# Four attention layers on one core: the softmax maxima move into the score products' contraction, and three small results are placed anew in PSUM

## What was changed

The turned maxima are no longer kept as a tile of their own. ScalarE writes them, repeated for every head of the unit, into rows 96 to 112 of the stacked queries: a row of ones and 16 rows of high and low parts. The stacked keys carry constants in the same rows that pick one head's pair, so a second score product contracts over 113 rows and needs no selecting product behind it. The maxima of unit n+1 are turned behind the outputs of unit n-2, before the second lot of side work of unit n, instead of at the start of unit n+1. The weighted values have a PSUM bank to themselves; turned outputs and turned maxima share the other, and the division of unit n-2 waits for the copy of the maxima of unit n+1. Weighted values now precede the turned outputs on TensorE. The masked layer's first products contract over its 48 rows of parts alone.

```diff
-        m_rows = sb("m_rows", [128, 2, 128], BF16)
-        select = sb("select", [128, 8, 128], BF16)
...
-        def att_bank(key):
-            return ps_d[att_use_of[key] % 2]
+        outputs_place, maxima_place = ps_d[0][:, 0:256], ps_d[0][:, 256:320].bitcast(BF16)
+        values_place = ps_d[1][:, 0:256]
...
                 def turn_maxima(n):
                     pe.wait_ge(m_ready.sem, m_ready.at(n))
-                    d = att_take(("MT", n))
-                    nc.tensor.transpose(d[:, 0:64].bitcast(BF16), m_parts[:, n % 2, :], ident_b[:]).then_inc(
+                    if n >= 1 and not is_masked(n - 1):
+                        pe.wait_ge(mt_out.sem, mt_out.at(n - 1))
+                    if n >= 4:
+                        pe.wait_ge(ot_out.sem, ot_out.at(n - 4))
+                    nc.tensor.transpose(maxima_place, m_parts[:, n % 2, :], ident_b[:]).then_inc(
                         *mt_full.rise(n))
...
-                            nc.tensor.matmul(to, k_stack(i)[0:ROWS, k, (h0 + u) // layer.group, cut],
-                                             q_stack(i)[0:ROWS, h0 + u, cut], start=True, stop=False)
-                            last = nc.tensor.matmul(to, select[:, u, :], m_rows[:, n % 2, :], start=False, stop=True)
+                            last = nc.tensor.matmul(to, k_stack(i)[0:MAX_ROWS, k, h0 + u, cut],
+                                                    q_stack(i)[0:MAX_ROWS, h0 + u, cut])
...
                 def turn_outputs(n):
                     pe.wait_ge(pv_out.sem, pv_out.at(n))
-                    d = att_take(("OT", n))
+                    if n >= 1:
+                        pe.wait_ge(ot_out.sem, ot_out.at(n - 1))
+                    if n + 2 < N and not is_masked(n + 2):
+                        pe.wait_ge(mt_out.sem, mt_out.at(n + 2))
+                    d = outputs_place
...
                 for n in range(N + 2):
-                    if n < N and not is_masked(n):
-                        turn_maxima(n)
                     if n + 1 < N:
                         for f in range(2):
                             scores_for_maxima(n + 1, f)
...
+                    if 1 <= n <= N:
+                        weighted_values(n - 1)
                     if n >= 2:
                         turn_outputs(n - 2)
-                    if 1 <= n <= N:
-                        weighted_values(n - 1)
+                    if n + 1 < N and not is_masked(n + 1):
+                        turn_maxima(n + 1)
                     if n < N:
                         for key in beside[n, 1]:
                             side_step(key)
...
+                def keep_maxima(n):
+                    act.wait_ge(mt_full.sem, mt_full.at(n))
+                    i, b, h0 = units[n]
+                    U, rows_n = layer_of(i).unit, MAX_ROWS - PR
+                    of = maxima_place[0:rows_n, :]
+                    nc.scalar.activation(q_stack(i)[PR:MAX_ROWS, h0:h0 + U, b * T:b * T + T],
+                                         of.unsqueeze(1).broadcast_to([rows_n, U, T]), ACT.Copy).then_inc(
+                        *mt_out.rise(n))
...
                 for n in range(N + 1):
-                    if n < N and not is_masked(n):
-                        act.wait_ge(mt_full.sem, mt_full.at(n))
-                        nc.scalar.activation(m_rows[:, n % 2, :], att_bank(("MT", n))[:, 0:64].bitcast(BF16),
-                                             ACT.Copy).then_inc(*mt_out.rise(n))
...
                     if is_masked(n + 1):
                         maxima_less_scores(n + 1)
+                    elif n + 1 < N:
+                        keep_maxima(n + 1)
                     if n < N:
                         for key in beside[n, 1]:
                             side_step(key)
...
                 def divide(n):
-                    dve.wait_ge(ot_full.sem, ot_full.at(n))
-                    d = att_bank(("OT", n))[:, 0:U * 32].rearrange("p (h e) -> p h e", e=32)
+                    if n + 3 < N and not is_masked(n + 3):
+                        dve.wait_ge(mt_out.sem, mt_out.at(n + 3))
+                    else:
+                        dve.wait_ge(ot_full.sem, ot_full.at(n))
+                    d = outputs_place[:, 0:U * 32].rearrange("p (h e) -> p h e", e=32)
...
+                def pick_maxima(s, first, sem, step):
+                    to = stacks[s][PR:MAX_ROWS, first * GT:(first + 16) * GT].rearrange("p (o h t) -> p o h t", o=2,
+                                                                                      t=GT)
+                    hi, lo = (ident[PR:MAX_ROWS, PR + c:PR + c + 8].unsqueeze(1).unsqueeze(3).broadcast_to(
+                        [MAX_ROWS - PR, 2, 8, GT]) for c in (1, 9))
+                    nc.vector.tensor_tensor(out=to, in0=hi, in1=lo, op=ALU.add).then_inc(sem, step)
...
-                            nc.vector.memset(stacks[s][PR:PR + 1, 40 * GT:48 * GT], 0.0).then_inc(
-                                *bias_cleared.rise(s))
-                    if n == first_unit[12]:
+                            pick_maxima(s, 32, *bias_cleared.rise(s))
+                    if n == 1:
+                        pick_maxima(1, 16, *cleared.rise("k1"))
+                    if n == first_unit[13]:
                         scale_query_bias(LAYERS[2])
```

More of the change, by code:

```diff
@@ L22 @@
 PR = 96
-ROWS = 97
+ROWS, MAX_ROWS = 97, 113
 Q_SLOTS = ((0, 0, 3), (0, 3, 2), (0, 5, 1))
@@ L300, in is_masked @@
             return 0 <= n < N and layer_of(units[n][0]).float_mask
[L302 to L307, removed]
         halves = [(n, f) for n in range(N) for f in range(2)]
@@ L349, in xattn_program @@
         const_ready = signal("const_ready")
-        const_ready.plan(["eye_b", "select", "mask_f", "count", "bias0", "bias1", "inverse", "ok", "factors"])
+        const_ready.plan(["eye_b", "mask_f", "count", "bias0", "bias1", "inverse", "ok", "factors"])
         cleared = signal("cleared")
@@ L353, in xattn_program @@
         values_cleared.plan(range(2))
-        cleared.plan(["no_max", "k0", "k1", "one0", "one1"])
+        cleared.plan(["no_max", "m_one", "one0", "one1", "k0", "k1"])
         tanh_ready = signal("tanh_ready")
@@ L640, in stack_keys @@
                             sp.wait_ge(bias_stored.sem, bias_stored.at("ok"))
+                        if i < 2:
+                            sp.wait_ge(cleared.sem, cleared.at(f"k{i}"))
                         row = bias_dram[1 if layer.key_tiles == 2 else 0, g * GT:(g + 1) * GT]
@@ L860, in side_step @@
                             last.then_inc(*s_full.rise(key))
[L862 to L868, removed]
                 def scores_for_maxima(n, f):
@@ L879, in scores_for_maxima @@
                         if i < 2:
-                            pe.wait_ge(cleared.sem, cleared.at("one1"))
+                            pe.wait_ge(cleared.sem, cleared.at(f"k{i}"))
                     if n >= 1:
                         pe.wait_ge(a_out.sem, a_out.at((n - 1, f)))
+                    rows_n = 6 * layer.head if layer.float_mask else ROWS
                     for j in range(U // 2):
@@ L885, in scores_for_maxima @@
                         last = nc.tensor.matmul(
-                            ps_a[f][:, j * KT * T:(j + 1) * KT * T], q_stack(i)[0:ROWS, h, cut],
-                            k_stack(i)[0:ROWS, :, h // layer.group, cut] if KT == 2 else
-                            k_stack(i)[0:ROWS, 0, h // layer.group, cut])
+                            ps_a[f][:, j * KT * T:(j + 1) * KT * T], q_stack(i)[0:rows_n, h, cut],
+                            k_stack(i)[0:rows_n, :, h // layer.group, cut] if KT == 2 else
+                            k_stack(i)[0:rows_n, 0, h // layer.group, cut])
                     last.then_inc(*a_full.rise((n, f)))
@@ L931, in weighted_values @@
                     pe.wait_ge(b_out.sem, b_out.at((n, 1)))
-                    d = att_take(("PV", n))
+                    if n >= 1:
+                        pe.wait_ge(pv_out.sem, pv_out.at(n - 1))
+                    d = values_place
                     for k in range(KT):
@@ L954, in _ @@
                     scores_for_maxima(0, f)
-                pe.wait_ge(const_ready.sem, const_ready.at("select"))
+                turn_maxima(0)
                 for n in range(N + 2):
-                    if n < N and not is_masked(n):
-                        turn_maxima(n)
                     if n + 1 < N:
@@ L1142, in _ @@
                 act.wait_ge(*last_low(LAYERS[0], ("o",)))
+                keep_maxima(0)
                 for n in range(N + 1):
-                    if n < N and not is_masked(n):
-                        act.wait_ge(mt_full.sem, mt_full.at(n))
-                        nc.scalar.activation(m_rows[:, n % 2, :], att_bank(("MT", n))[:, 0:64].bitcast(BF16),
-                                             ACT.Copy).then_inc(*mt_out.rise(n))
                     if n < N:
@@ L1163, in _ @@
                         width = layer_of(units[n - 1][0]).unit * 32
```

(14 more changed lines are left out.)

## The program it belongs to

```python
def attention(q, k, v, key_bias):            # per sequence and head
    s = einsum("qd,kd->qk", q, k) * scale + key_bias
    p = exp(s - s.max(-1, keepdims=True))
    return (p @ v) / p.sum(-1, keepdims=True)

x = layer0(x, ctx)          # 16 heads of 16, MLP
x = layer1(x, ctx, mask)    # 32 heads of 8, float mask
x = layer2(ctx, x, mask)    # 16 heads of 16, keys from both, MLP
x = layer3(x, ctx, mask)    # 16 heads of 16, gated residual
```

## The kernel as it stood

| stretch (us of the span) | layer | PE busy us | DVE | ACT | POOL | granted PE clock |
|---|---|---|---|---|---|---|
| 48 to 320 | 0 | 208.72 | 150.86 | 121.44 | 114.83 | 0.91 |
| 340 to 680 | 1 (masked) | 257.68 | 204.70 | 202.97 | 158.19 | 0.87 |
| 700 to 1060 | 2 | 300.90 | 224.44 | 169.62 | 117.04 | 0.95 |
| 1080 to 1240 | 3 | 138.92 | 106.03 | 76.19 | 51.65 | 0.97 |

### Its profile

The page is one execution under the profiler, slowest core; times in us unless marked ns, Lnnn a source line. Parts: engine busy times, 40 slices in busy tenths (PEclk is TensorE's granted clock), DMA queues, the critical chain, the costliest instruction groups (busy, mean ns, idle before and its releaser), DMA issues.

```text
span 1261.5 us, 29206 instructions
## 1 busy us (share of the span) xinstructions
PE 983.9 (78%) x10976; PEld 854.8 (68%) x10976; DVE 758.6 (60%) x2901; ACT 612.8 (49%) x1483; POOL 483.1 (38%) x437
## 2 busy tenths in 40 slices
PE   2666777778788967676687767888888988889987
PEld 2656767667777855565566656777777877778765
DVE  6564655554566756365576565666666666557764
ACT  2253445443476656465565333554544554454543
POOL 2263444443454545254353132332332433442320
PEclk9797999999999978787887887999999999989998
DMA  3973444453234325523533664352562434247771
GB/s 98 241 196 66 108 113 100 86 135 63 72 70 87 84 53 103 100 72 62 112 94 84 151 130 101 102 126 80 123 135 74 98 79 91 66 97 163 174 161 43
DMA packets 117546, 132.21 MB, mean 105 GB/s; under 512 B 15760, under 2 KB 103840, under 8 KB 111648
## 3 DMA queue, kind: packets, MB, share of 16 engines
q1 hardware_dynamic: 85440, 98.73, 34.7%
q10 hardware_dynamic: 31968, 31.61, 10.7%
HBM read 91.76 MB, written 38.54 MB: 103 GB/s over the span
## 4 chain that ended last, share of the span: by engine, by line
PE 53%; DVE 14%; ACT 11%; DMA 9%; issue 6%; POOL 5%; SPq 1%; ACTq 1%; DVEq 0%; POOLq 0%
PE ps_s L736 28%; DMA c_lo<-ct 6%; PE ps_d L937 6%; PE ps_b L908 4%; PE ps_b L919 3%; PE ps_b L910 3%; PE ps_a L885 3%; PE ps_s L750 3%; DVE m_neg L1376 3%; ACT parts L1052 2%; PE ps_d L947 2%; DVE t L1276 2%; ACT t L1068 2%; ACT t L999 2%; POOL w_big_lo L1494 2%
## 5 line engine op out<-in xcount | busy, mean ns | idle before, releaser
L1153 ACT ACTIVATE probs<-ps_b 128x512 f32<-128x512 f32 x384 | 212.3, 596 | 198.7 <-PE ps_b L910 129.3
L1376 DVE TENSOR_REDUCE m_neg<-ps_a 128x4 f32<-128x512 f32 (+1 forms) x256 | 164.2, 683 | 43.2 <-PE ps_a L885 43.1
L908 PE MATMUL ps_b<-stacks 97*128 97x128 bf16 x1024 | 143.9, 230 | 38.2 <-ACT m_rows L1146 38.0
L1511 POOL TENSOR_TENSOR parts<-t,parts 128x512 bf16<-128x512 f32 x72 | 82.7, 1148 | 229.6 <-DVE parts L1286 229.6
L885 PE MATMUL ps_a<-stacks 97*128 97x128 bf16 (+1 forms) x1280 | 123.9, 236 | 26.1 <-DVE m_neg L1366 21.7
L910 PE MATMUL ps_b<-m_rows,select 128*128 128x128 bf16 x1024 | 143.4, 229 | 0.0
L908 PEld LDWEIGHTS ps_b<-stacks 97*128 97x128 bf16 x1024 | 102.7, 103 | 52.4 <-ACT m_rows L1146 48.9
L937 PE MATMUL ps_d<-probs,values 128*32 128x128 f32 x3072 | 133.4, 295 | 0.0
L885 PEld LDWEIGHTS ps_a<-stacks 97*128 97x128 bf16 x1280 | 85.6, 100 | 41.5 <-DVE m_neg L1366 25.9
L1276 DVE SCALAR_TENSOR_TENSOR t<-ps_s,cols_L,parts 128x256 f32<-128x256 f32 (+1 forms) x104 | 45.8, 479 | 105.9 <-ACT parts L1052 105.9
L910 PEld LDWEIGHTS ps_b<-m_rows,select 128*128 128x128 bf16 x1024 | 105.8, 103 | 0.2
(11 more groups left out here) (180 smaller groups left out, 2927.8 us busy)
## 6 DMA issues: line engine op xcount, KB each, us to landing
q_parts<-parts SPq DMA_DIRECT2D x32, 384.0 KB, 2.8
k_parts<-parts SPq DMA_DIRECT2D x32, 384.0 KB, 2.7
stacks<-q_parts SPq DMA_DIRECT2D x32, 384.0 KB
stacks<-k_parts SPq DMA_DIRECT2D x96, 128.0 KB
stacks<-k_parts SPq DMA_DIRECT2D x32, 384.0 KB
stacks<-q_parts SPq DMA_DIRECT2D x32, 256.0 KB
x_in<-x_after ACTq DMA_DIRECT2D x24, 256.0 KB, 9.1
x_tok<-x_after ACTq DMA_DIRECT2D x24, 256.0 KB, 5.7
```

Of the source, the lines that this page charges most:

```text
L908: nc.tensor.matmul(to, k_stack(i)[0:ROWS, k, (h0 + u) // layer.group, cut], q_stack(i)[0:ROWS, h0 + u, cut], start=True, stop=False)
L1153: nc.scalar.activation(probs[:, (2 * n + f) % 4, :], ps_b[f][:], ACT.Exp, scale=-1.0 if is_masked(n) and f else 1.0).then_inc(*b_out.rise( ...
L1376: nc.vector.tensor_reduce(out=m_neg[:, p, f * (U // 2):(f + 1) * (U // 2)], in_=ps_a[f][:].rearrange("p (h k) -> p h k", h=U // 2), axis=A ...
L1511: nc.gpsimd.tensor_tensor(out=parts[n % 2][0:rows_n, 2, 0:tiles, :], in0=temp(key)[0:rows_n, 0:tiles, :], in1=parts[n % 2][0:rows_n, 1, 0: ...
```

## Forecast, written ahead of the run

No single engine full: a loop of TensorE (busiest, 53% of the chain of waits), VectorE and ScalarE with short waits. 1261 - 85 gross gain + 45 loss gives about 1221 us, range 1172 to 1268.

## On the chip

New time over old: 1.0259, so slower.

The changed kernel takes 1293.76 us (median of four runs, 1289.04 to 1295.97) against 1262.97 us before: a ratio of 1.0259, 95% interval 1.0215 to 1.0303. It is slower by 2.6%, some 33 us.

What follows compares the result with a forecast made beforehand.

Steps and rivals of the forecast that it cites:

- 60 us for 1024 products: Selecting products on TensorE, eight in each of 128 unmasked units: removing them saves 59 ns each, 0.47 us a unit, 60 us.
- 25 us of waits: TensorE's 38.0 us wait for the copied maxima and the turn's 29.4 us for the division: 25 us saved from both.
- The gross gain: In the unmasked units: 60 us of removed products plus 25 us of shorter waits, 85 us in all.
- The loss: 45 us of the gain lost to the division waiting for the wider copy and to larger VectorE fills at layer borders.
- the second wait: The turn of the maxima waiting for the division, 29.4 us: much should go, but it may return in another form.
- The rival: Maxima, turn, wide copy, division, side work loop through VectorE, longer than a unit: 90 us against 60, about 1290; slower 0.17.
- the prediction's own 0.75 us: ScalarE's wider copy of the maxima: 0.75 us more a unit at 1024 elements, 0.32 at 512 (layer 2), 68 us.
- The masked layer: The layer outside the 128 unmasked units (layers 0, 2 and 3): it hardly changes.

## Review

### Why the prediction was wrong

The forecast was 1221 us, a gain of 40: 85 us gross (60 us for 1024 products at the 59 ns between their starts, 25 us of waits for the copied maxima and the division) less 45 us for a copy eight (or four) times as wide, for a division that waits for it and for larger fills. The time went up by about 33 us instead. The gross gain is the step that failed: nothing of the 85 us came. The loss was sized fairly, some 30 us against 45.

**The main cause: two added costs of about 13 and 17 us, with nothing gained to set against them.** The new order and shared bank alone, with selecting products and narrow copy kept, took 1272.63 us, 1.04% slower than the kernel before. With the selecting products taken out as well, and the copy still at 128 elements, it was 1277.03 us, 1.24%. The wide copy on top of that is the changed kernel, 2.59%. So the new order cost about 13 us, the width about 17, and the products earned nothing. The split depends on which step is taken first: in the old order the width cost about 34 us, and the new order then added next to nothing (1.024 without it, 1.0259 with it).

**The removed products earned nothing.** With the copy narrow in both, the new order took 1272.63 us with the selecting products and 1277.03 us without; in the old order, 1258.44 us without them stands beside about 1262 us with them (ratio 0.9968). Issuing each second score product of the changed kernel twice, which puts 60 us of work back, took 1287.46 us, no more than the changed kernel itself. The prediction took the step between the starts of 1024 products as time on the path. The step was read rightly, and TensorE did lose that work (from first to last start the second score products of all units took 122.5 us before and 57.5 us after), but a unit does not end with its products. In the new order TensorE waits for VectorE's maxima at the turn, and the saved time went there: with the narrow copy that wait was 57.7 us with the selecting products and 93.5 us without, and doubling the products of the changed kernel took it from 98.5 back to 65.9 us. Where the waits do not give way, products count, though not in full: in the old order with the wide copy TensorE's waits for the copy and for the division stayed near (120 us, then 113), and the same doubling cost about 25 us (15 by the medians).

**The rest of the gain went into the clock.** The granted clock fell from 0.913 to 0.886 over the span and from 0.95 to 0.86 in 700 to 1060 us, so some 293 us were run at the lower of the two levels instead of 219, and a product that starts every 0.12 us at the higher starts every 0.21 us there. The 3216 products of the projections and the MLP, the same in all these kernels, were busy 453.5 us before and 474.2 us after; in the new order with the narrow copy they took 455.1 us with the selecting products and 482.7 us without. Those 28 us and the 36 us of longer wait at the turn come to about the 60 us; the split is an estimate from two traces. Eight empty products a unit, put where TensorE waits for the maxima, brought the clock to 0.915 and the time to 1282.21 us: about 14 us back for work that does nothing. The prediction left the clock out.

**The waits that were to go came back elsewhere.** The wait for the copied maxima fell from 38.0 to 15.7 us and the wait for the division at the turn from 29.4 to 0.7 us, but with the maxima turned ahead of the side work TensorE stood 98.5 us for them and VectorE 148.6 us for the copy. The prediction said that the second wait "may come back in another form" and still counted 25 us.

**The rival was right in its time, 1290 us, by luck, and half right in its cause.** It named the loop of maxima, turn, copy, division and side work, and priced it at 90 us against a gain of 60. The 90 us took 0.7 us for every one of 128 units, although the prediction's own 0.75 us holds for half of them and 0.32 us for the others, 68 us in all. The loop exists: VectorE's share of the chain rose from 14% to 24%. But it cost about 13 us with the narrow copy and 17 more with the wide one, and the gain was absent: two errors that cancelled. Freeing the division from the copy, with the turned maxima placed behind the weighted values, took 1293.58 us, no change: TensorE waited for ScalarE instead, 62.9 us. Which of its parts makes the new order dear, the turn ahead of the side work or the shared bank, was not separated.

**The wide copy was sized rightly as work; what it costs hangs on where it stands.** It added 67 us to ScalarE, as reckoned. In the old order, where the products wait for it directly, 2.7% of the time, about 34 us, hung on its width (ratios 1.024 wide, 0.9968 narrow); the new order hides half of that and costs about as much itself, so that with the wide copy the two orders take the same time (1.024 and 1.0259, within their intervals).

### What to carry to other kernels

Before a removed product is counted at its step, look at what ends the wait behind it: where TensorE stands for another engine once in a unit, work taken away ahead of that wait can make the wait longer (57.7 to 93.5 us here), and may lower the granted clock as well. Moving work from an engine with 78% to one with 49% helps only where the second does not stand between two of the first's steps; here a copy that grew from 0.28 us to 1.01 or 0.59 us a unit, 67 us in all, cost about half of that in such a place. A reordering is best run by itself, with the old work in it: here that one run gave the price of the new order, about 13 us, outright. A price found so holds for the kernel that it was found in: with the wide copy the same order cost next to nothing.

### What the runs showed of the hardware

Work that computes nothing made a kernel faster: with eight empty products a unit in TensorE's waiting time the granted clock went from 0.886 to 0.915 and the time from 1293.76 to 1282.21 us (ratios to the kernel before 1.0259 and 1.0149).

The width of a ScalarE copy counted by elements a partition, over 17 partitions as over 128. Over 17 partitions the copy took 585 ns at its shortest, in the 512-element form, and 1013 ns at its longest, in the 1024-element form, which is 0.84 ns an element, as the prediction had from copies over 128 partitions (0.83). The Trainium skill ("ScalarE: Activation LUTs", section "What ACT_TABLE_LOAD costs") gives one element a cycle and lane at 1.2 GHz, 0.833 ns; the trace agrees.

The masked layer, which the prediction left unchanged, got shorter: from VectorE's first to its last pass over the masked scores 344.2 us before (337.0 to 681.2) and 333.4 us after (345.6 to 679.0). With the new order alone it was 347.4 us (338.1 to 685.5). In the seven other kernels with the changed products it was 329.9 to 339.3 us. So it comes with the changed products, of which the masked layer's own products have only the contraction over 48 rows instead of 97; the cause was not looked for.
